# Expert weights summed over heads on GpSimd, the softmax factor moved into ScalarE's mask, and two attention turns moved to the next head's start

## What was changed

In PEER, the inverse softmax sums (`inv_sums`) are taken two places earlier on VectorE and go into the mask as a per-head scale and bias, so that a mask is eight activations instead of two; the diagonals are gone. GpSimd adds the heads' weights pairwise (8 to 2 for `left`, 8 to 4 for `tail`), and `back` has 6 matmuls with the identity instead of 16 with the diagonals. The ReLU and the residual of `x1` go from VectorE to ScalarE and GpSimd, its normalisation from VectorE to ScalarE; parts of the GELU go from GpSimd to ScalarE. On TensorE `back` comes after `front_rows`. In the attention `inv` and `out` are the first turn of head 3 and 6 instead of the last one of head 2 and 5.

```diff
-            if h == 2 and not first(t):
-                kinds.append("inv")
-            if h == 5 and not first(t):
-                kinds.append("out")
-            return kinds
+            lead = {3: ["inv"], 6: ["out"]}.get(h, []) if not first(t) else []
+            return lead + kinds
...
+            def left_sum(t):
+                g.wait_ge(p_weight, 2 * t + 2 + FREE)
+                nc.gpsimd.tensor_tensor(left[0:ROWS, 0:4, 0:HALF], left[0:ROWS, 0:4, 0:HALF], left[0:ROWS, 4:8, 0:HALF],
+                                        ALU.add).then_inc(p_lsum, 1)
+                g.wait_ge(p_lsum, 2 * t + 1)
+                nc.gpsimd.tensor_tensor(left[0:ROWS, 0:2, 0:HALF], left[0:ROWS, 0:2, 0:HALF], left[0:ROWS, 2:4, 0:HALF],
+                                        ALU.add).then_inc(p_lsum, 1)
+            def tail_sum(t):
+                g.wait_ge(p_tail, 2 * t + 2)
+                nc.gpsimd.tensor_tensor(tail[0:ROWS, 0:4, :], tail[0:ROWS, 0:4, :], tail[0:ROWS, 4:8, :],
+                                        ALU.add).then_inc(p_tsum, 1)
+            def x1_add(t):
+                g.wait_ge(x1_relu, t + 1)
+                g.wait_ge(x_again, 16 * t + 16)
+                nc.gpsimd.tensor_tensor(xs[0:ROWS, ds(t, 1), :], xs[0:ROWS, ds(t, 1), :], xres[0:ROWS, :].unsqueeze(1),
+                                        ALU.add).then_inc(x1_sum, 1)
...
# GpSimd's step, after
                 if there(t - 2):
                     pair_scores(t - 2, 0)
                     pair_scores(t - 2, 1)
+                if there(t - 3):
+                    coefficients(t - 3)
...
+                    chosen(t - 2, 0)
                     lower_rows(t - 2, 0)
+                    chosen(t - 2, 1)
                     lower_rows(t - 2, 1)
-                if there(t - 1):
-                    gelu_half(t - 1)
+                if there(t):
+                    x1_add(t)
                 if there(t - 3):
                     norm_scale(t - 3, ln3_act, ln3_pool)
+                if there(t - 2):
+                    left_sum(t - 2)
                 if there(t):
-                    inv_std(2 * t, x1_dve, 3 * t + 3, x1_rstd, 0)
+                    x1_scale(t)
                 if there(t - 2):
-                    coefficients(t - 2)
+                    tail_sum(t - 2)
                 if there(t - 3):
                     norm_low(t - 3, xA, ln3_act, ln3_done)
...
# ScalarE
+            def mask_scale(t):
+                act.wait_ge(p_rz, t + 1)
+                act.wait_ge(p_exp, 2 * t + 2 + FREE)
+                nc.scalar.mul(nz[0:ROWS, :], rz[0:ROWS, :], MASK_SCALE).then_inc(p_scale, 1)
+                nc.scalar.mul(zsum[0:ROWS, :], rz[0:ROWS, :], -0.5).then_inc(p_scale, 1)
             def mask(t, k):
                 act.wait_ge(p_pick, picked(t, 3, k))
-                nc.scalar.activation(left[0:ROWS, hs, :], left[0:ROWS, hs, :], ACT.Relu, scale=MASK_SCALE,
-                                     bias=nhalf[0:ROWS, 0:1]).then_inc(p_mask, 1)
+                act.wait_ge(p_scale, 2 * t + 2)
+                for h in range(4 * k, 4 * k + 4):
+                    last = nc.scalar.activation(left[0:ROWS, h, :], left[0:ROWS, h, :], ACT.Relu,
+                                                scale=nz[0:ROWS, h:h + 1], bias=zsum[0:ROWS, h:h + 1])
+                last.then_inc(p_mask, 1)
-            def diagonals(t):
...
-                for h in range(HEADS):
-                    last = nc.scalar.mul(diag[0:ROWS, h, :], ident[0:ROWS, 0:ROWS], rz[0:ROWS, h:h + 1])
+            def x1_positive(t):
+                act.wait_ge(s1_dense, t + 1 + FREE)
+                nc.scalar.activation(xs[0:ROWS, ds(t, 1), :], psOut.unsqueeze(1), ACT.Relu).then_inc(x1_relu, 1)
+            def x1_rows(t):
+                act.wait_ge(x1_rstd, 4 * t + 4)
+                act.wait_ge(f_tr, t + FREE)
+                nc.scalar.activation(row[0:ROWS, :].unsqueeze(1), xs[0:ROWS, ds(t, 1), :], ACT.Identity,
+                                     scale=rstd[0:ROWS, 0:1], bias=rstd[0:ROWS, 1:2]).then_inc(x1_norm, 1)
...
# VectorE's step
-                    if there(t - 2) and n == 2:
+                    if there(t - 2) and n == 0:
                         inv_sums(t - 2)
-                    if there(t) and n == 5:
-                        x1_piece(t, 0)
-                        x1_piece(t, 1)
-                        x1_piece(t, 2)
-                    if there(t) and n == 6:
-                        x1_piece(t, 3)
+                    if there(t) and n == 4:
+                        x1_moments(t)
...
# TensorE
-                for e, rows_ in enumerate((left, tail)):
-                    for h in range(HEADS):
-                        last = mm(psP[:, ROWS * e:ROWS * (e + 1)], rows_[0:ROWS, h, 0:HALF],
-                                  diag[0:ROWS, h, :], start=h == 0, stop=h == HEADS - 1)
+                for e, (rows_, n) in enumerate(((left, HEADS // 4), (tail, HEADS // 2))):
+                    for h in range(n):
+                        last = mm(psP[:, ROWS * e:ROWS * (e + 1)], rows_[0:ROWS, h, 0:HALF], idr,
+                                  start=h == 0, stop=h == n - 1)
...
-                if there(t - 2):
-                    back(t - 2)
                 if more:
                     sage_sum(t + 1)
...
                 if there(t):
                     front_rows(t)
+                if there(t - 2):
+                    back(t - 2)
```

More of the change, by code:

```diff
@@ L52 @@
 BN_SCALE = float(1.0 / (1.0 + 1e-5) ** 0.5)
-REPLACED = -1.5 * 2.0 ** 125
-MASK_SCALE = -(2.0 ** -125)
+REPLACED = -1.5 * 2.0 ** 120
+MASK_SCALE = -(2.0 ** -120)
 HALF_EXACT = 2047
@@ L327, in build @@
         x1_rstd = sem("x1_rstd")
+        x1_relu = sem("x1_relu")
+        x1_sum = sem("x1_sum")
+        p_scale = sem("p_scale")
+        p_lsum = sem("p_lsum")
+        p_tsum = sem("p_tsum")
+        g_act = sem("g_act")
         x1_norm = sem("x1_norm")
@@ L350, in build @@
         p_weight = sem("p_weight")
-        p_diag = sem("p_diag")
         b_p = sem("b_p")
@@ L356, in build @@
         g_pool = sem("g_pool")
-        g_tanh = sem("g_tanh")
         g_done = sem("g_done")
@@ L420, in build @@
             x1_norm, f_tr, f_trT, f_q, f_qT, f_simS, f_hid, f_hidT, p_top, p_grid,
-            p_exp, p_weight, p_diag, b_p, b_pS, b_up, b_upS, g_done, x2_done,
+            p_exp, p_weight, b_p, b_pS, b_up, b_upS, g_done, x2_done,
             n_aggT, x3_done, x4_tr, x4_trT, k_high, k_low, q_high, q_low, v_set, out_free)
@@ L582, in _ @@
             with sp.Fori(0, TILES - 1) as t:
-                sp.wait_ge(tr_dve, taken(t + 1, "dve", place(1, 5, 4)))
+                sp.wait_ge(tr_dve, taken(t + 1, "dve", place(1, 6, 1)))
                 sp.dma_start(out.rearrange("(t p) n -> p t n", p=ROWS)[:, ds(t, 1), :], outs).then_inc(stored, 16)
@@ L586, in _ @@
                 sp.sem_inc(out_free, 1)
-            sp.wait_ge(tr_dve, taken(TILES, "dve", place(TILES, 5, 1)))
+            sp.wait_ge(tr_dve, taken(TILES, "dve", place(TILES, 6, 1)))
             sp.dma_start(out[NODES - ROWS:NODES, :], outs).then_inc(stored, 16)
@@ L738, in shift @@
                                         ).then_inc(p_shift, 1)
+            def left_sum(t):
[9 more added lines that the diff above has]
+                                        ALU.add).then_inc(p_tsum, 1)
             def gelu_tile(t):
-                g.wait_ge(f_hidT, t + 1 + FREE)
-                nc.gpsimd.tensor_tensor(gt1[:, :], hidT[:, :], hidT[:, :], ALU.mult).then_inc(g_pool, 1)
-                g.wait_ge(g_pool, 4 * t + 1)
+                g.wait_ge(g_act, 3 * t + 1)
                 g.nop(nofuse=True)
-                nc.gpsimd.tensor_scalar(gt1[:, :], gt1[:, :], GELU_A, 1.0, ALU.mult, ALU.add).then_inc(g_pool, 1)
-                g.wait_ge(g_pool, 4 * t + 2)
+                nc.gpsimd.tensor_scalar(gt1[:, :], gt1[:, :], 1.0, None, ALU.add).then_inc(g_pool, 1)
+                g.wait_ge(g_pool, 2 * t + 1)
                 nc.gpsimd.tensor_tensor(gt1[:, :], gt1[:, :], hidT[:, :], ALU.mult).then_inc(g_pool, 1)
[L750 to L753, removed]
             def gelu_end(t):
@@ L757, in gelu_end @@
                     g.wait_ge(b_coef, t)
-                g.wait_ge(g_pool, 4 * t + 4)
+                g.wait_ge(g_act, 3 * t + 3)
                 nc.gpsimd.tensor_tensor(gelu[:, :], gt1[:, :], hidT[:, :], ALU.mult).then_inc(g_done, 1)
@@ L770, in residual2, with x1_scale @@
                                         ALU.add).then_inc(x2_done, 1)
+            def x1_add(t):
[3 more added lines that the diff above has]
+                                        ALU.add).then_inc(x1_sum, 1)
+            def x1_scale(t):
+                g.wait_ge(x1_dve, 2 * t + 2)
+                g.nop(nofuse=True)
+                nc.gpsimd.tensor_scalar(rstd[0:ROWS, 0:1], mv[0:ROWS, 0, 1:2], LN_EPS, None, ALU.add).then_inc(x1_rstd, 1)
+                nc.gpsimd.tensor_scalar(rstd[0:ROWS, 1:2], mv[0:ROWS, 0, 0:1], -1.0, None, ALU.mult).then_inc(x1_rstd, 1)
```

(96 more changed lines are left out.)

## The computation

```python
# second SAGE layer, then the residual
h = relu(mean @ Wl1.T + bl1 + h @ Wr1.T);  x = x + h
# PEER, per node and head
q = layernorm(x) @ w_q * BN;  sim = einsum(queries, keys)
v0, i0 = top_k(sim[0], 16)
all_scores = v0[..., :, None] + i0[..., None, :]
scores, pk_indices = top_k(all_scores, 16)
h = gelu(q . weights_down[pk_indices]) * softmax(scores)
x = x + einsum(h, weights_up[pk_indices])
# attention, per head
attn = softmax(q @ k.T / sqrt(dk));  x = x + concat(attn @ v) @ wo
```

## Where the time went without the edit

| what | value |
|---|---|
| time, median of 3 runs | 1046.65 us (1046.23 to 1047.23) |
| the profiled execution's own time | 1048.37 us, span 1045.5 us |
| busy, whole span | PE 977.2, DVE 666.5, ACT 452.5, POOL 212.4 us |
| busy of 50 us of the PEER loop (350 to 400 us) | PE 48.69, DVE 48.42, ACT 29.95, POOL 31.03 us |
| busy of 80 us of the attention (820 to 900 us) | PE 78.00, DVE 51.33, ACT 42.17, POOL 1.85 us |
| granted TensorE clock, mean | 0.987 of full speed (1.00 in both stretches) |

### Profiler output for the unedited kernel

One profiled execution on the slowest core, in us unless ns is written; L12 is line 12 of the kernel. 1 busy time (PEld: TensorE's weight loads), 2 busy tenths in 40 slices (PEclk: granted clock), 3 DMA queues, 4 the chain that ended last, 5 costly groups with the idle time before them and its releaser, 6 DMA issues.

```text
span 1045.5 us, 21562 instructions
## 1 busy us (share of the span) xinstructions
PE 977.2 (93%) x7340; PEld 703.7 (67%) x7340; DVE 666.5 (64%) x1954; ACT 452.5 (43%) x1034; POOL 212.4 (20%) x357
## 2 busy tenths in 40 slices
PE   4999998989999999878999799999999999999997
PEld 2555565756666677778787455457778777877775
DVE  7999562599999999970223444217567666666653
ACT  6444310145555555552211333226455544554552
POOL 3111000145666666871000000000000000000000
PEclk9999999999999999998999899999999999999999
DMA  5600100000000000400000153100000000000000
GB/s 140 167 2 1 59 3 1 12 11 13 10 10 10 10 10 10 154 5 3 1 3 1 41 129 66 33 1 1 11 0 10 10 10 10 0 10 10 10 0 20
DMA packets 23404, 26.29 MB, mean 25 GB/s; under 512 B 7751, under 2 KB 14151, under 8 KB 23345
## 3 DMA queue, kind: packets, MB, share of 16 engines
q1 hardware_dynamic: 23345, 25.48, 8.7%
HBM read 19.06 MB, written 2.56 MB: 21 GB/s over the span
## 4 chain that ended last, share of the span: by engine, by line
PE 60%; DVE 24%; issue 6%; ACT 6%; POOL 1%; DMA 1%; DVEq 1%; SPq 0%; ACTq 0%; POOLq 0%
PE ps L1763 10%; PE ps L2081 7%; PE ps L1989 7%; PE ps L2064 6%; DVE i L1387 5%; PE ps L1770 4%; PE ps L1783 4%; PE ps L2039 4%; DVE work L1417 4%; DVE v L1385 4%; PE ps L1659 3%; PE ps L2040 3%; DVE z L1415 3%; PE ps L1670 3%; DVE nmax L1552 3%
## 5 line engine op out<-in xcount | busy, mean ns | idle before, releaser
L1094 ACT ACTIVATE adj<-ps,nmax 125x226 f32<-125x226 f32 (+3 forms) x160 | 123.7, 778 | 143.4 <-DVE nmax L1552 74.6
L1552 DVE TENSOR_REDUCE nmax<-ps 125x1 f32<-125x1250 f32 x80 | 115.7, 1446 | 32.0 <-PE ps L2040 31.0
L2064 PEld LDWEIGHTS ps<-ident,adj 125*125 125x125 f32 x800 | 118.4, 187 | 17.7 <-issue 0.8
L2064 PE MATMUL ps<-ident,adj 125*125 125x125 f32 x800 | 128.0, 274 | 0.7 <-DVE wC L1568 0.3
L1763 PE MATMUL ps<-wD,colB 128*125 128x512 f32 x200 | 91.2, 598 | 6.1 <-ACT regB L1109 4.4
L815 POOL COPY adj<-rinv 125x512 f32<-125x512 f32 x10 | 6.2, 616 | 440.3 <-DVE rinv L1590 440.3
L2039 PE MATMUL ps<-adj,regA 128*125 128x512 f16 (+2 forms) x240 | 85.7, 357 | 1.3 <-ACT adj L1094 1.2
L2040 PE MATMUL ps<-adj,regA 128*125 128x512 f16 (+2 forms) x240 | 81.1, 338 | 0.0
L1763 PEld LDWEIGHTS ps<-wD,colB 128*125 128x125 f32 x200 | 36.1, 188 | 49.3 <-issue 43.1
L1387 DVE FIND_INDEX8 i<-v,work 125x8 uint32<-125x256 f32 x160 | 64.0, 418 | 0.0
L1385 DVE MAX8 v<-work 125x8 f32<-125x256 f32 x160 | 55.3, 411 | 10.6 <-ACT work L935 10.6
(11 more groups left out here) (267 smaller groups left out, 2114.6 us busy)
## 6 DMA issues: line engine op xcount, KB each, us to landing
xres<-in_x SPq DMA_DIRECT2D x10, 250.0 KB
out_x<-adj SPq DMA_DIRECT2D x10, 250.0 KB
adj<-adj SPq DMA_DIRECT2D x8, 208.5 KB, 4.0
regA<-in_x SPq DMA_DIRECT2D x1, 1500.0 KB
wA<-in_Wl0T SPq DMA_DIRECT2D x1, 1024.0 KB, 12.6
wB<-in_Wr0T SPq DMA_DIRECT2D x1, 1024.0 KB, 18.4
wC<-in_Wl1T SPq DMA_DIRECT2D x1, 1024.0 KB, 16.2
wD<-in_Wr1T SPq DMA_DIRECT2D x1, 1024.0 KB, 18.7
```

The source lines that it names most:

```text
L1094: nc.scalar.activation(probs[h % 2][:, lo:hi], psScore(h % 2)[:, lo:hi], ACT.Exp, bias=nmax[0:ROWS, h:h + 1], accum_out=psum_p[0:ROWS, i, ...
L1552: nc.vector.tensor_reduce(nmax[0:ROWS, h:h + 1], psScore(h % 2), X, ALU.max, negate=True).then_inc(a_max, 1)
L2064: last = tr(psTP[bank][:, ROWS * (k - lo):ROWS * (k - lo + 1)], probs[h % 2][:, ROWS * k:ROWS * (k + 1)], idr)
```

## Timing with the edit

New time over old: 1.0214, so slower.

The changed kernel took 1069.49 us (1067.65 to 1071.67) against 1046.94 us before: 2.1% slower, ratio 1.0214 (95% interval 1.0200 to 1.0228). The forecast was 1039 us, faster.

What follows compares the result with a forecast made beforehand. The prediction took TensorE and VectorE, both 97% busy, to bound the PEER loop, and TensorE the attention. From 1046.65 us it took 8 for the attention and 0 for PEER: about 1039 us, between 1027 and 1051.

Steps and rivals of the forecast that it cites:

- The work taken away: PEER step: TensorE's back falls from 32 passes to 12, 2.4 us less; VectorE loses residual and normalisation, 1.2 us less.
- The relay adds up to about 27 us a step: PEER loop: x1's longer path through ScalarE, GpSimd and VectorE uses up the room; stage gains nothing, within 5 us.
- At best a step is 1.2 us shorter: PEER loop: upper limit of the gain, from VectorE's lost work; some 8 to 12 us over the stage.
- The other side: PEER loop: GpSimd sets the pace, each step 1.5 us longer, 15 us in all; 1053 us; chance of slower 0.21.
- The attention gains 8 us: Attention: inv and out no longer wait about 0.5 us each for their bank; 9 to 10 us over ten tiles, 8 kept.

## Afterwards

### Why the prediction was wrong

The kernel became 22.5 us slower mainly because a step of the PEER loop went from 27.0 to 29.4 us, 16.8 us over the seven steps in the middle of the loop. The main cause: TensorE stands idle for 3.7 us in every step, ahead of the transposes of x1's normalised rows, and then runs the head sum (`back`) and part of the next query at a lower clock. Those rows now come 8.1 us behind the dense product instead of 5.3, since they pass ScalarE, GpSimd, VectorE, GpSimd (behind 2.1 us of head sums) and ScalarE; and the head sum's matmuls, which used to stand in that gap, had to move behind it and shrank. With most of the sum that stands in this relay left out, and nothing else changed, the kernel took 1058.6 us, 10.9 less; with the idle gap filled by added matmuls, which kept the clock up, 1064.0 us, 5.5 less; with x1's ReLU, residual and normalisation put back on VectorE 1055.7 us, 13.8 less.

- *The work taken away.* The prediction said that TensorE would lose 2.4 us a step and VectorE 1.2. The work is indeed gone: at full clock the head sum's matmuls took 1.50 us instead of 3.84, and VectorE's two instructions have left it. But the 3.84 us had covered the relay. Taking them away did not shorten TensorE's cycle, it opened a wait.
- *The relay adds up to about 27 us a step, so the PEER stage changes by at most 5 us either way.* This step failed; 29.4 us were measured, and 24 us more up to the attention's first score. The term that was put at nothing is the clock: behind the idle gap it was 0.67 and 0.86 of full speed, and head sum and query took 6.91 instead of 5.24 us, 1.7 us a step. The rest was sized nearly right, a little short: with the gap filled by added matmuls and x1's moments moved to where VectorE hardly waits for them, a step was TensorE's round alone, from one dense product to the next: 8.2 us of relay and 19.5 us of work, 27.6 us; with the 1.7 us for the clock that makes the measured step. The prediction does not say how its 27 us add up; the two sums on GpSimd, which it priced at 2.7 us, took 3.3 (1.27 + 0.73 + 1.26).
- *At best a step is 1.2 us shorter, by VectorE's lost work.* VectorE now reaches x1's moments before the residual is there and stops for 2.9 us, more than the 1.2 us that it was relieved of. In the changed kernel this is hidden: with the moments moved back by one place it took 1068.8 us, the same. But it is a second cycle of 28.2 us, and it holds the step there once the first is shortened, by filling the gap (1064.0 us) or by cutting the sum (1058.6 us).
- *The other side: GpSimd becomes the pacemaker.* This way to a slower kernel was put at 1.5 us more a step and 1053 us; the direction came, for another reason, and the growth was 2.4 us a step. With 1 us of GpSimd's work per step cut behind the relay, the kernel took 1069.3 us, the same. So it is not GpSimd's load that counts but what it does between two pieces that another engine needs. Nor does their order alone help: with the scale ahead of the sum TensorE waited at the transposes for 2.2 us and at the head sum for another 1.3, and the kernel took 1075.1 us.
- *The attention gains 8 us.* Mis-sized: alone, the two moved turns gave 2.3 us by the medians, with an interval of 0.1 to 2.6 us for the gain. The waits of 0.5 us ahead of each turn did vanish, but a later turn of the head now waits 1.0 us a tile until ScalarE has copied the bank of the inverse sums. The prediction counted the waits removed and did not follow the bank to its next user.

What the runs do not settle: the 2.9 us by which the loop's second step began later, a start that varies by more than that between the variants (249.2 to 254.9 us), and the 4.3 us by which the stretch from the ninth step to the attention got longer. No run put the head sum's matmuls alone back into their old place on TensorE; that they could not start there is read from the trace, where their last input is ready only 8.4 us behind the dense product.

### What to carry to other kernels

Where two engines are both nearly full, add the step up as cycles through all engines that tie one step to the next, not as loads; a saving on one engine may be the very work that hid another's latency. A wait that a change opens on TensorE can cost more than its length, and the clock behind it has to be priced too: here a wait of 3.7 us brought 1.7 us of slower matmuls. When a turn is moved to where its buffer is free, follow the buffer to the one who needs it next.

### What the runs showed of the hardware

TensorE's clock fell behind gaps of a few us although it was busy for most of each step: from 250 to 440 us, with one gap of 3.7 us a step the mean was 0.93, with gaps of 2.2 and 1.3 us 0.90, with one of 2.25 us 0.97. Added short fp16 matmuls in the gap of 3.7 us kept it at 1.00. In the kernel before, where most steps have no gap over 0.7 us, it was 0.99, and one step there shows that shorter waits did it too: behind waits of 1.46 and 0.67 us the clock was 0.60 and then 0.83 in the next two stretches of 3 us, and the query product took 5.46 us instead of 3.84.

```profile
425.82 0.65 PE L1633 MATMUL ps<-ident,row 125*128 125x125 f32 x4 [1.46 <-DVE row L1368]
427.13 5.46 PE L1770 MATMUL ps<-colB,wA 128*128 128x125 f32 x32 [0.67 <-ACT colB L925]
```

VectorE's normalisation (tensor_scalar, 125x512 float32) took 0.53 us in the kernel before and 1.36 us (median of ten) with the same instruction back in the changed kernel, where a GpSimd add of 1.26 us had begun 0.18 us ahead of it. In its first two instances there, with no GpSimd add beside it, it took 0.55 and 0.53 us; in the kernel before, the GpSimd product next to it began 0.23 us behind it. The instruction and its neighbours on GpSimd:

```profile
347.15 1.37 DVE L1420 TENSOR_SCALAR row<-xs,mv,rstd 125x512 f32 x1
```
```profile
346.97 1.26 POOL L753 TENSOR_TENSOR work<-work 125x512 f32<-125x512 f32 x1
348.19 1.35 POOL L639 TENSOR_TENSOR regA<-norm_x,regA 125x512 f32 x1
```

VectorE's instruction ended at 348.52, 0.3 us behind the end of the first of these adds, so most of its 1.37 us passed beside that add. The Trainium skill ("SBUF — State Buffer", the section on who interferes with whom) says that VectorE in its two-port mode and GpSimd share one port pair, and that whichever issued first keeps it for a whole instruction. The rows fit that only roughly: a full wait for the add and then 0.53 us would end at 348.76, 0.24 us later than it did. The profile does not tell in which mode the instruction ran, and no run here changed the order of these two alone.
